# Six chained attentions on one core: each engine gets its own order of steps, and long TensorE steps may be issued as two halves

## What was changed

Each step of a unit now has one list entry with a default position and, in a dictionary, positions for single engines: `p` TensorE, `q` TensorE's second half of the step, `a` ScalarE, `d` VectorE, `g` GpSimd, `s` the DMA queue. Each engine walks its own list. For `pq`, `pk` (attentions 1 to 5), `pvv`, `pvg`, `opr`, `ff1` and attention 3's `ff2`, a `q` position lets TensorE issue the step's second half (the second 256 columns of the bank) elsewhere; where `q` is within 0.001 or so of the first, both stay together. All positions are new, those of `nmt`, `pvg` and `pvout` too, which were the same for all attentions; `nat` and `st` keep theirs. The turns of the three banks are assigned in the order of TensorE's list and of VectorE's releasing steps. `pvg` counts its semaphore once per half, so that ScalarE's exponential may take a `pt` buffer after the first half. The copies of `pq` and `pk` have a semaphore each. The product of `rec` with the mask is written as a `scalar_tensor_tensor`.

```diff
-PRE = {
-    3: [("ldn", 0, -17.8), ("xtr", 0, -15), ("ctr", 0, -14.3), ("pq", 0, -10.5), ("pql", 0, -9.45),
-        ("pk", 0, -9.3), ("pkl", 0, -9.25), ("q0b", 0, -8.1), ("e0", 0, -8), ("len", 0, -7.4),
-        ("pen", 0, -3.1), ("qin", 0, -2), ("kin", 0, -1.9), ("pen", 1, -1.4), ("qin", 1, -1.3),
-        ("kin", 1, 1.4), ("pvv", 0, 1.5)],
...
-POST = {
-    3: [("otr", 0, 14.1), ("res", 0, 16.45), ("otr", 1, 16.8), ("lnA", 0, 17.9), ("lnB", 0, 20.5),
-        ("xff", 0, 23.85), ("ff1", 0, 24.5), ("ff2", 0, 25), ("lnA", 1, 26.2), ("lnB", 1, 30.1),
-        ("lnA", 2, 32.4), ("lnB", 2, 33.8)],
...
+STEPS = {
...
+    2: [("xtr", 0, -14.993, {"a": -14.681}), ("xtl", 0, -14.433),
+        ("pq", 0, -13.604, {"q": -13.603, "a": -13.097, "d": -6.324}), ("pql", 0, -13.389), ("q0b", 0, -7.775),
+        ("pk", 0, -10.558, {"q": -10.333, "a": -10.906, "d": -14.344}), ("pkl", 0, -9.356), ("qin", 0, -11.546),
+        ("pen", 0, -11.566), ("e0", 0, -7.336), ("len", 0, -7.139), ("kin", 0, -9.443), ("qin", 1, -8.389),
+        ("kin", 1, -5.054), ("pen", 1, -8.502), ("pvv", 0, 0.508, {"q": 0.509, "a": 0.071, "d": 5.049}),
+        ("otr", 0, 12.175, {"d": 12.531}), ("res", 0, 15.565), ("otr", 1, 17.905, {"d": 18.411}),
+        ("lnA", 0, 21.541, {"g": 20.878}), ("lnB", 0, 23.438, {"d": 22.664, "g": 24.818}), ("msk", 0, 34.273),
+        ("nmt", 0, 3.804, {"g": 0.569, "s": 5.582}), ("pvout", 0, 11.827), ("pvg", 0, 11.576, {"q": 11.577}),
+        ("nmt", 1, 7.757, {"g": 7.243, "s": 7.943}), ("pvout", 1, 16.99), ("pvg", 1, 14.776, {"q": 15.996})],
+    3: [("ldn", 0, -24.891), ("xtr", 0, -14.692, {"a": -14.749}), ("ctr", 0, -13.746, {"a": -13.614, "d": -16.423}),
+        ("pq", 0, -12.659, {"q": -12.644, "a": -12.316, "d": -13.818}), ("pql", 0, -11.388),
+        ("pk", 0, -10.422, {"q": -10.421, "a": -9.832, "d": -5.52}), ("pkl", 0, -9.324), ("q0b", 0, -10.221),
+        ("e0", 0, -8.126), ("len", 0, -7.485), ("pen", 0, -9.171), ("qin", 0, -7.718), ("kin", 0, -10.252),
+        ("pen", 1, -3.506), ("qin", 1, -3.293), ("kin", 1, -3.486),
+        ("pvv", 0, 1.809, {"q": 1.81, "a": 1.376, "d": -0.675}), ("otr", 0, 14.237, {"d": 14.421}), ("res", 0, 15.731),
+        ("otr", 1, 16.381, {"d": 16.972}), ("lnA", 0, 17.056, {"g": 16.692}), ("lnB", 0, 19.217, {"d": 18.5, "g": 19.976}),
+        ("xff", 0, 22.472, {"a": 22.933}), ("ff1", 0, 24.186, {"q": 24.187, "a": 24.002}),
+        ("ff2", 0, 25.479, {"q": 25.646, "d": 25.119}), ("lnA", 1, 26.075, {"g": 26.506}),
+        ("lnB", 1, 31.115, {"d": 28.796, "g": 33.126}), ("lnA", 2, 37.648, {"g": 37.072}),
+        ("lnB", 2, 45.373, {"d": 43.122, "g": 46.637}), ("nmt", 0, 3.221, {"g": 4.402, "s": 0.955}), ("pvout", 0, 12.448),
+        ("pvg", 0, 10.361, {"q": 12.235}), ("nmt", 1, 7.785, {"g": 7.336, "s": 6.992}), ("pvout", 1, 15.161),
+        ("pvg", 1, 14.81, {"q": 15.496})],
...
 def plan():
-    def add(at, kind, n, i, first=5):
-        out.append((at, first, len(out), (kind, n, i)))
+    def add(at, kind, n, i, own="", first=5):
+        places = {who: round(at, 4) for who in USERS[kind]}
+        for who, shift in own.items() if own else ():
+            places[who] = round(8 * n + shift, 4)
+        out.append((round(at, 4), first, len(out), (kind, n, i), places))
...
-        for i in range(2):
-            add(8 * n + 4 * i + 3.2, "nmt", n, i)
-            add(8 * n + 4 * i + LAG + 4.4, "pvout", n, i)
-            add(8 * n + 4 * i + LAG + 4, "pvg", n, i, 2)
...
 class Order:
+        self.by = {}
+        for who in "pqadgs":
+            own = [(places[who], first, k, e) for _, first, k, e, places in stages if who in places]
+            self.by[who] = [(e, 1 if who == "q" else 0, at, first, k) for at, first, k, e in sorted(own)]
...
-                for at, e in enumerate(win.order):
+                for at, (e, part) in enumerate(win.by["p"]):
...
+                    halves = range(2) if part is None else (part,)
...
-                            for j in range(2):
+                            for j in halves:
...
-                        pe.wait_ge(exp_done, nth(("st", n, 4 * i + 3)))
-                        if i == 0:
+                        pe.wait_ge(exp_done, nth(("st", n, 4 * i + (1 if part == 0 else 3))))
+                        if i == 0 and part != 1:
...
-                        last.then_inc(pv_done, 1)
+                            last.then_inc(pv_done, 1)
...
-                for e in win.order:
+                for e in win.by["a"]:
...
-                            act.wait_ge(pv_done, nth(("pvg", m, p // 4)))
+                            act.wait_ge(pv_done, 2 * nth(("pvg", m, p // 4)) - 1 + p % 4 // 2)
```

More of the change, by code:

```diff
@@ L145, in plan @@
             add(8 * n - 12, "ldx", n, 0)
-        for kind, i, at in PRE[a] + POST[a]:
-            add(8 * n + at, kind, n, i)
+        for kind, i, at, *own in STEPS[a]:
+            add(8 * n + at, kind, n, i, *own)
         if a == 4 and n % B < 2:
@@ L151, in plan @@
         for p in range(PAIRS):
-            add(8 * n + p, "nat", n, p, 0)
-            add(8 * n + p + LAG, "st", n, p, 1)
-        for i in range(2):
-            add(8 * n + 4 * i + 3.2, "nmt", n, i)
-            add(8 * n + 4 * i + LAG + 4.4, "pvout", n, i)
-            add(8 * n + 4 * i + LAG + 4, "pvg", n, i, 2)
+            add(8 * n + p, "nat", n, p, first=0)
+            add(8 * n + p + LAG, "st", n, p, first=1)
     return out
@@ L169, in __init__ @@
     def __init__(self, stages):
-        self.order = [e for *_, e in sorted(stages)]
+        self.order = [e for _, _, _, e, _ in sorted(stages, key=lambda s: s[:3])]
         self.place = {e: k for k, e in enumerate(self.order)}
+        self.by = {}
+        for who in "pqadgs":
+            own = [(places[who], first, k, e) for _, first, k, e, places in stages if who in places]
+            self.by[who] = [(e, 1 if who == "q" else 0, at, first, k) for at, first, k, e in sorted(own)]
+        halved = {e for e, *_ in self.by["q"]}
         self.kinds, self.bank = {}, {}
+        for e in self.order:
+            self.kinds.setdefault(e[0], []).append(e)
         uses, held = [0] * MISC, {}
         turn = list(range(MISC))
-        for e in self.order:
+        freeing = [s for s in self.by["d"] if s[0][0] in RELEASE and not (s[0][0] == "xfl" and attention(s[0][1]) == 5)]
+        for e, part, *_ in sorted(self.by["p"] + self.by["q"] + freeing, key=lambda s: s[2:]):
             kind, n, i = e
-            self.kinds.setdefault(kind, []).append(e)
-            if kind in RELEASE and not (kind == "xfl" and attention(n) == 5):
-                del held[RELEASE[kind]]
+            if kind in RELEASE:
+                del held[RELEASE[kind], n, 0]
             if kind not in MISC_KINDS or (kind == "ott" and attention(n) == 0):
                 continue
-            if kind in ("ff2a", "ff2") and "ff2" in held:
-                self.bank[e] = held["ff2"], uses[held["ff2"]]
+            if part == 1:
+                if not self.keeps(e):
+                    del held[e]
+                continue
+            tail = ("ff2", n, 0)
+            if kind in ("ff2a", "ff2") and attention(n) != 3 and tail in held:
+                self.bank[e] = held[tail], uses[held[tail]]
             else:
@@ L190, in __init__, with keeps @@
                 if kind == "ff2a":
[L191 to L196, removed]
+                    held[tail] = bank
+                elif self.keeps(e) or e in halved:
+                    held[e] = bank
+            if kind == "ff2" and attention(n) != 3:
+                held.pop(tail)
+        self.by["p"] = [(e, (part if e in halved else None))
+                        for e, part, *_ in sorted(self.by["p"] + self.by["q"], key=lambda s: s[2:])]
+        for who in "adgs":
+            self.by[who] = [e for e, *_ in self.by[who]]
+    @staticmethod
+    def keeps(e):
+        kind, a = e[0], attention(e[1])
+        return (kind == "e0" or kind in ("pq", "pk") and a > 0 or kind == "xtr" and a in SPLIT_X
+                or kind == "xff" and a == 1)
     def nth(self, e, like=lambda n, i: True):
@@ L202, in nth @@
         return sum(like(n, i) for kind, n, i in self.kinds[e[0]] if self.place[kind, n, i] <= self.place[e])
-    def before(self, e, kind, like):
-        return sum(like(n, i) for _, n, i in self.kinds.get(kind, ()) if self.place[kind, n, i] < self.place[e])
     def total(self, kind, like):
@@ L408, in _ @@
                 sp.dma_start(bias_f[:], t["qk_row"]).then_inc(bias_in, 16)
-                for e in win.order:
+                for e in win.by["s"]:
                     if e[0] == "wld" and attention(e[1]) == 0:
@@ L511, in _, with open_bank, filled @@
             def _(pe):
-                def open_bank(e):
+                def open_bank(e, part=None):
                     bank, count = win.bank[e]
-                    if count > 1:
+                    if count > 1 and part != 1:
                         pe.wait_ge(misc_out[bank], count - 1)
```

(33 more changed lines are left out.)

59 lines of the change are left out of this document (22 added, 37 removed), and 36 rows, old and new, of the table STEPS.

## What the kernel has to compute

```python
# attention 0 (layer 0): cross attention to ctx, two masks, LayerNorm after
# attention 1 (layer 1): cross attention to ctx, LayerNorm, feed-forward 256->1024 (tanh)->256, LayerNorm
# attention 2 (layer 2): causal self attention, LayerNorm
# attention 3 (layer 2): cross attention, LayerNorm, feed-forward 256->256->256, LayerNorm
# attention 4 (layer 3): LayerNorm, self attention
# attention 5 (layer 3): LayerNorms of q, k and v, cross attention, LayerNorm, feed-forward 256->1024 (relu)->256
scores = jnp.einsum('bhqd,bhkd->bhqk', qp, kp)
attn = jax.nn.softmax(scores / sqrt(HD), axis=-1)
out = jnp.einsum('bhqk,bhkd->bhqd', attn, vp)
y = x + out @ Wo.T + bo
```

## Where the time went without the edit

| | |
|---|---|
| time, median of 3 runs | 2735.64 us (2723.91 to 2744.1) |
| the profiled execution: its span | 2738.8 us |
| TensorE matmuls busy | 2564.0 us (94%), 23424 instructions |
| VectorE busy | 1839.7 us (67%) |
| ScalarE busy | 1349.9 us (49%) |
| GpSimd busy | 942.9 us (34%) |
| chain that ended last | TensorE 80%, VectorE 9%, ScalarE 6%, issue 3% |

### Profiler output for the unedited kernel

One profiled execution on the slowest core, in us unless ns is written; L12 is line 12 of the kernel. 1 busy time (PEld: TensorE's weight loads), 2 busy tenths in 40 slices (PEclk: granted clock), 3 DMA queues, 4 the chain that ended last, 5 costly groups with the idle time before them and its releaser, 6 DMA issues.

```text
span 2738.8 us, 59469 instructions
## 1 busy us (share of the span) xinstructions
PE 2564.0 (94%) x23424; PEld 1944.6 (71%) x23424; DVE 1839.7 (67%) x3835; ACT 1349.9 (49%) x2001; POOL 942.9 (34%) x1158
## 2 busy tenths in 40 slices
PE   7999999989999999988888888989999899999998
PEld 4777777667777778766665665666676668888877
DVE  4666666586666665677767777888878885555552
ACT  0333333344444444444445565666666565555543
POOL 0011111144444443344434565566443342222220
PEclk7999999999999999999999999999999999999999
DMA  3220100122111111122222222222322221111110
GB/s 93 73 74 26 33 26 22 51 72 69 57 57 61 63 57 42 66 86 75 74 82 84 89 76 73 70 74 72 128 87 86 78 84 65 65 67 66 61 61 13
DMA packets 125932, 181.67 MB, mean 66 GB/s; under 512 B 39657, under 2 KB 45977, under 8 KB 125466
## 3 DMA queue, kind: packets, MB, share of 16 engines
q1 hardware_dynamic: 105178, 174.97, 18.5%
q0 software_dynamic: 20480, 2.91, 0.8%
HBM read 40.12 MB, written 4.19 MB: 16 GB/s over the span
## 4 chain that ended last, share of the span: by engine, by line
PE 80%; DVE 9%; ACT 6%; issue 3%; SPq 1%; DMA 1%; POOL 0%; ACTq 0%; DVEq 0%
PE ps_pv L759 11%; PE ps_nat L567 10%; PE ps_st L588 8%; PE ps_misc L855 8%; PE ps_misc L681 5%; PE ps_misc L791 4%; ACT pt L922 4%; PE ps_misc L718 3%; PE ps_misc L824 3%; PE ps_nat L571 3%; PE ps_misc L770 2%; PE ps_misc L826 2%; PE ps_misc L825 2%; DVE mx L1139 2%; PE ps_st L592 2%
## 5 line engine op out<-in xcount | busy, mean ns | idle before, releaser
L922 ACT ACTIVATE pt<-ps_st 128x1024 f32<-128x1024 f32 (+1 forms) x768 | 758.5, 988 | 633.6 <-PE ps_st L592 277.7
L1139 DVE TENSOR_REDUCE mx<-ps_nat 128x4 f32<-128x1024 f32 x640 | 781.8, 1222 | 411.9 <-PE ps_nat L567 283.7
L1260 POOL DMA_DIRECT2D q_st<-shifts_t x640 | 378.9, 598 | 676.4 <-DVE shifts_t L1154 675.6
L588 PE MATMUL ps_st<-q_st,k_st 64*128 64x256 f32 (+1 forms) x2560 | 325.3, 332 | 91.6 <-ACT pt L922 90.2
L759 PE MATMUL ps_pv<-pt,vaug 128*32 128x256 f32 (+1 forms) x6144 | 374.5, 386 | 0.0
L588 PEld LDWEIGHTS ps_st<-q_st,k_st 64*128 64x128 f32 x2560 | 195.2, 187 | 245.6 <-issue 171.3
L1292 POOL TENSOR_TENSOR xn<-xn,tiles 128x512 f32<-128x512 f32 x128 | 163.8, 1280 | 556.7 <-DVE xn L993 313.7
L567 PE MATMUL ps_nat<-k_st,q_st 64*128 64x256 f32 (+1 forms) x2560 | 270.9, 287 | 24.3 <-DVE mx L1139 15.2
L759 PEld LDWEIGHTS ps_pv<-pt,vaug 128*32 128x32 f32 x6144 | 183.9, 113 | 130.2 <-issue 22.1
L1284 POOL TENSOR_TENSOR rstd<-var,half_pow 128x2 f32<-128x2 f32 x144 | 101.6, 709 | 464.4 <-DVE var L989 463.4
L855 PE MATMUL ps_misc<-weights,hT 128*128 128x256 f32 x1024 | 235.5, 381 | 0.0
(11 more groups left out here) (141 smaller groups left out, 4609.2 us busy)
## 6 DMA issues: line engine op xcount, KB each, us to landing
k_st<-qk SPq DMA_DIRECT2D x480, 128.0 KB, 2.1
q_st<-qk SPq DMA_DIRECT2D x480, 128.0 KB
q_st<-shifts_t POOLq DMA_DIRECT2D x640, 4.0 KB, 1.7
weights<-in_weights SPq DMA_DIRECT2D x19, 512.0 KB, 4.6
cT<-in_ctx_t SPq DMA_DIRECT2D x32, 256.0 KB, 2.8
cn<-in_ctx SPq DMA_DIRECT2D x32, 256.0 KB, 2.8
xT<-in_x_t SPq DMA_DIRECT2D x16, 256.0 KB, 4.1
xn<-in_x SPq DMA_DIRECT2D x16, 256.0 KB, 2.7
```

Of the source, the lines that this page charges most:

```text
L588: return nc.tensor.matmul(ps_st[:, j, kh, 0:S - q0], lhs, rhs, start=kh == first, stop=last)
L922: nc.scalar.activation(pt[:, g % PT_SLOTS, :, 0:used], ps_st[:].rearrange("p j a b -> p j (a b)")[:, :, 0:used], ACT.Exp, scale=SCALE).the ...
L1139: last = nc.vector.reduce_max(out, ps_nat[:], AX)
L1260: nc.gpsimd.dma_start(rows[:, b], shifts_t[32 * b:32 * b + 32, i, :]).then_inc(split_in[rot][i], 16)
```

## Measured

The kernel now needs 4.0% less time.

| | before | after |
|---|---|---|
| time, median | 2733.19 us (4 runs, 2723.91 to 2744.1) | 2625.12 us (4 runs, 2618.97 to 2630.97) |
| ratio | | 0.960, 95% interval 0.9568 to 0.9632 |
| profiled execution: its time / its span | - / 2738.8 us | 2630.97 us / 2629.2 us |
| TensorE busy | 2564.0 us | 2539.4 us |
| TensorE idle (span less busy) | 174.8 us | 89.8 us |

A forecast was written before the change was run, and what follows sets the result against it. TensorE was taken as the bound; 60 us for filled slots, 10 for row-maximum waits and 5 for the clock made 75, cut to 67 off 2,735.6 us. It predicted 2,669 us, within 2,625 to 2,735 us.

The forecast's parts named there:

- Only TensorE's idle time can be saved, as no matmul is removed: Whole kernel: TensorE is the bound, busy 369.61 of 420 us in attention 3's stretch; the change removes and adds no matmul.
- Empty slots cost one exponential each, and filling them in attentions 2, 3 and 4 is worth 60 us: TensorE's slots without other work: filling them saves 33 us in attention 3, 16 in attention 4, perhaps 15 in attention 2.
- Separate orders save a further 10 us of the waits for the row maximum: TensorE's waits for the row maximum, 18.1 us: own orders for the other engines should save 10 us of them.
- The clock gives back 5 us: Attention 3's stretch: the granted clock of 0.95 may come back in part with less idle time, 5 us.
- Many halves stay together and bring nothing, and the later pv groups cost something: Halves left adjacent bring nothing; later-ending pv groups hold the exponential's buffers longer; so 67 us is taken instead of 75.
- Attentions 0, 1 and 5 were taken for full: Empty slots were listed only for attentions 2, 3 and 4; the sum held no slot saving for attentions 0, 1, 5.
- The way to a slower kernel: VectorE and ScalarE: 0.15 us more per pair over 768 pairs, 115 us, some 2,785 us; slower by over 1%: 0.13.

## Looking back

### Why the prediction was right in direction and too small in size

The forecast was 2,669 us, 67 us less; the change brought 108 us (2733.2 to 2625.1 us, ratio 0.960), to the very edge of the range's low end. The main cause of the measured outcome: TensorE, which is busy for 94% of the time, lost 85 us of idle time and with it 24 us that the lower of its two clock levels (1.2 instead of 2.4 GHz) had cost, because its steps were laid out so that every slot (the time between one pair of heads and the next) has work while ScalarE's exponential runs, and because the other engines, VectorE above all, got orders of their own, so that each step's input is ready when its new slot comes. TensorE's layout does not work alone. With TensorE's new layout but one shared order in attentions 1 to 4 the kernel took 2,899.9 us, slower than before; with VectorE alone put back into the shared order, 2,817.6 us; with four steps moved into the empty slots of the old kernel and nothing else, 2,781.7 us, slower too; with the same four moves and two of VectorE's steps ahead of TensorE's, 2,702.8 us, 1.1% faster than before. The reverse, new orders for the other engines with TensorE's steps at their old places, was not run, so what the orders bring by themselves is open. The new code with all the old positions took 2,732.8 us, so nothing came from the code itself.

What failed in the forecast are terms of its sum: it took 10 us off for row maxima, where they cost 15 us more, 5 us for the clock, where it gave 24, and nothing for the other small waits, which gave 30; it then took 8 us back. With 70 us for the filled slots this makes, up to rounding, the 110 us between the two profiled spans.

Point by point:

- *Only TensorE's idle time can be saved, as no matmul is removed.* Nearly: idle time fell from 174.8 to 89.8 us, but 24.6 us of busy time went too, by the clock, under unchanged matmuls.
- *Empty slots cost one exponential each, and filling them in attentions 2, 3 and 4 is worth 60 us.* Right in place and close in size, though the forecast's own parts, 33, 16 and 15 us, add up to 64. TensorE's waits for the exponential before the scores fell by 70 us in all (90.2 to 20.3 us): by 40.0 us in attention 3 (forecast 33), 16.3 in attention 4 (forecast 16) and 15.9 in attention 2 (forecast 15). That last 15 was lucky: two slots with an exponential of 0.81 us make 26 us, and 11.8 us of waits are left there. Issuing the halved steps whole left a slot of attention 4 empty again and cost 16.3 us there.
- *Separate orders save a further 10 us of the waits for the row maximum.* This step failed twice. The waits for the row maximum rose from 18.1 to 32.7 us, 20.6 of them in attention 3. Most of these 20.6 us come right behind a VectorE operation that ran beside an addition on GpSimd and was stretched by it, 11.5 us behind one of 0.17 us that took 1.3 us; VectorE is now busy for 346 of 377 us there, 21 us more than before for the same work. And the separate orders are no side term: they decide whether the filled slots pay. With TensorE's new places kept and without them in attentions 1 to 4 the kernel takes 275 us more, 192 of these for VectorE's order alone. What was missed is that a step in a new slot brings its feeder and its reader with it, if all engines walk one list: the old kernel with its context transpose moved by half a slot waited 52.5 us in attention 3 for VectorE's masking of the context.
- *The clock gives back 5 us.* Mis-sized: it gave back 24 us, (1 - clock) x span falling from 63 to 39 us. The mean in attention 3, 0.95, was rightly seen as tied to its many waits, but only a quarter of what it cost there (0.05 x 412 = 21 us) was counted and nothing elsewhere. In the old kernel with four steps moved, TensorE waited up to 4.5 us there and the clock fell to 0.90; with two of VectorE's steps moved ahead as well, these waits went and it rose to 0.99. The tie is not one to one, though: that last kernel still had 42 us of idle time in attention 3, against 50 us at 0.95 before.
- *Many halves stay together and bring nothing, and the later pv groups cost something.* Too pessimistic. With every halved step issued whole at the place of its second half the kernel took 2,667.8 us, 43 us more, 12 of these in attention 0, which the forecast left out.
- *Attentions 0, 1 and 5 were taken for full.* Attention 1 gave 18 us, by 9 us less idle time and 9 us less busy time, and attentions 0 and 5 together 9 us. Many small waits, of 4 to 8 us each in the list of TensorE's waits, went too: by idle time, 85.0 - 69.9 (exponential before the scores) + 14.6 (row maximum) = 30 us that no term held.
- *The way to a slower kernel, other engines' new orders putting a long step ahead of a row maximum.* As a loss larger than the gain it did not happen. In small it did, as the longer waits for the row maximum in attention 3 show, and in large it happened when VectorE's order was undone: VectorE stood 4.39 us for a half-done projection, and TensorE 3.15 us behind it.

### What to carry to other kernels

Where one engine is the bound and works between short dependent steps of another, list its work slot by slot: each empty slot costs about one run of the dependency (here the sum was 64 us, and 70 us of such waits went). Then ask of each moved step who feeds it and who reads it, and give these their own place in their own engine's order; with one shared list, a moved step can cost four times what the filled slot saves (a 4.10 us stand for a 1.02 us wait). Look also at what a step gets as its neighbour on the other engines: a VectorE operation of 0.17 us on the way to a row maximum took 1.3 us beside an addition on GpSimd. And count the clock: (1 - granted clock) x span was 63 us here, and 24 us of it came back as the waits went.

### What the runs showed of the hardware

VectorE's masking of the context (128x256, f32, SBUF to SBUF) took 0.34 to 0.35 us in all 32 runs before and in all 32 after, when hardly any GpSimd work ran beside it. With its transpose moved in the old kernel it always had GpSimd's work beside it. In 14 cases this was an operation of 128x2, with at most the last 0.06 us of an addition, and the masking took 0.34 to 0.36 us; in the other 18 it was an addition of 128x512 (1.3 us), and the masking took 0.76 to 1.45 us and ended 0.15 us after the addition. After the change the same happened to a shift operation of 128x16 in attention 3: 15 of 32 took 1.28 to 1.30 us instead of 0.17 us and ended 0.03 us after GpSimd's addition.

The Trainium skill, "SBUF — State Buffer", section "SBUF: two separate sides", says that VectorE and GpSimd share a pair of ports as an exclusive lock: of a VectorE operation that is in a two-port mode or has two SBUF inputs, and a GpSimd operation, the one that starts first has the pair for its whole length, and the other blocks. The ends of the stretched operations agree with a block until the addition is done. Which of the two came first the records do not settle: in 9 of the 18 cases the masking's record begins up to 0.04 us ahead of the addition's. In which mode VectorE ran is not shown by any run. So a step moved in time can also get slower.
